# Group norm and attention on one core: two small statistics products and one wait of TensorE move

### What is the reference?

```
h = group_norm(x, 32 groups) * gn_w + gn_b
q, k, v = split(einsum('bchw,oc->bohw', h, qkv_w) + qkv_b, 3)
attn = softmax(einsum('bnc,bmc->bnm', q, k) / sqrt(512), axis=-1)
h = einsum('bnm,bmc->bnc', attn, v)
out = x + einsum('bchw,oc->bohw', h, proj_w) + proj_b
```

### Which lines change?

Both small products stand one tile of V later on PE: that of the means before tile 1 and no longer before tile 0, that of the variances before tile 3 and no longer before tile 2. On DVE `group_deviation` comes after the first two shifts and no longer before them; `rsqrt_seed` comes after `running_sum(0, 1)` and no longer after `p_lo_half(0, 0)`. In batch 15, `outputs_by_tile` no longer waits for all four pairs of the second half of P ahead of its first product; its first output tile (j = 0) waits at key tile m for pair m // 2. Nothing is added to the work or taken from it.

```diff
             def outputs_by_tile():
-                pe.wait_ge(p_lod, at(b, 2 * Q, 2 * Q))
                 for j in range(CT):
                     js = slice(j * P, (j + 1) * P)
                     for m in range(NT):
+                        if j == 0:
+                            pe.wait_ge(p_lod, at(b, 2 * Q, Q + m // 2 + 1))
                         mm = product(4 + j, (v_hi[:, m, js], v_lo[:, m, js]),
...
             for m in range(NT):
-                if nxt is not None and m == 0:
+                if nxt is not None and m == 1:
                     pe.wait_ge(s_out7, at(b, 4, 4))
                     group_mean_mm(pe, nxt, STAT_BANK)
-                if nxt is not None and m == 2:
+                if nxt is not None and m == 3:
                     group_var_mm(pe, nxt, STAT_BANK)
                 v_tile(m)
...
             running_max(1, 3)
-            if nxt is not None:
-                group_deviation(dve, nxt, STAT_BANK)
             shift(0, 0)
             shift(0, 1)
+            if nxt is not None:
+                group_deviation(dve, nxt, STAT_BANK)
             v_lo_half(0)
             running_sum(0, 0)
             p_lo_half(0, 0)
-            if nxt is not None:
-                rsqrt_seed(dve, nxt, STAT_BANK)
             shift(0, 2)
             v_lo_half(1)
             running_sum(0, 1)
+            if nxt is not None:
+                rsqrt_seed(dve, nxt, STAT_BANK)
             p_lo_half(0, 1)
```

More of the change, by code:

```diff
@@ L1000, in dve_batch @@
             running_max(1, 3)
+            shift(0, 0)
+            shift(0, 1)
             if nxt is not None:
                 group_deviation(dve, nxt, STAT_BANK)
-            shift(0, 0)
-            shift(0, 1)
             v_lo_half(0)
```

### What does the profiler show before the change?

How to read it: one execution, slowest core, us unless ns; L and a number is a source line. 1 busy time by engine, 2 the same in 40 slices (tenths; PEclk the granted TensorE clock), 3 DMA queues, 4 the chain that set the end, 5 groups by cost and what they waited for, 6 DMA issues and landing times.

```text
span 2047.8 us, 25723 instructions
## 1 busy us (share of the span) xinstructions
PE 2012.2 (98%) x8864; PEld 1659.3 (81%) x8864; DVE 1633.7 (80%) x2058; ACT 923.8 (45%) x1262; POOL 342.1 (17%) x324
## 2 busy tenths in 40 slices
PE   8999999999999999999999999999999999999998
PEld 6778888888888888888888888888888888888887
DVE  7688886978779687796978879787796877969776
ACT  6454344544435453444543445444354544445441
POOL 3030210302103030120302103021030301203010
PEclk8999999999999999999999999999999999999999
DMA  5322324223151330524223242231514304242231
GB/s 207 153 93 75 132 93 164 92 101 131 64 184 72 139 137 23 182 89 167 92 79 126 92 164 92 106 131 59 184 72 142 135 25 180 92 164 92 82 103 41
DMA packets 59160, 233.12 MB, mean 114 GB/s; under 512 B 3328, under 2 KB 3328, under 8 KB 50944
## 3 DMA queue, kind: packets, MB, share of 16 engines
q1 hardware_dynamic: 59008, 232.80, 30.9%
q0 software_dynamic: 128, 0.01, 0.0%
HBM read 192.43 MB, written 40.37 MB: 114 GB/s over the span
## 4 chain that ended last, share of the span: by engine, by line
PE 94%; DVE 4%; issue 1%; ACT 0%; DMA 0%; POOL 0%; DVEq 0%; SPq 0%; ACTq 0%; POOLq 0%
PE ps L353 31%; PE ps L354 31%; PE ps L355 31%; DVE acc L889 1%; DVE h_lo L311 1%; DVE bn L238 1%; DVE st L895 0%; PE ps L246 0%; DVE wm_lo L520 0%; PE ps L403 0%; DVE res L324 0%; DVE ws_lo L415 0%; DVE xs_b L330 0%; DMA raw<-in_qkv_w 0%; DVE msum L242 0%
## 5 line engine op out<-in xcount | busy, mean ns | idle before, releaser
L353 PE MATMUL ps<-pt_hi,v_hi 128*128 128x512 f32 x1024 | 399.1, 390 | 3.6 <-DVE pt_lo L913 2.5
L355 PE MATMUL ps<-pt_hi,v_lo 128*128 128x512 f32 x1024 | 399.1, 390 | 0.0
L354 PE MATMUL ps<-pt_lo,v_hi 128*128 128x512 f32 x1024 | 399.0, 390 | 0.0
L353 PE MATMUL ps<-g_hi,h_hi 128*128 128x512 f32 x896 | 348.5, 389 | 0.0
L354 PE MATMUL ps<-g_lo,h_hi 128*128 128x512 f32 x896 | 348.5, 389 | 0.0
L355 PE MATMUL ps<-g_hi,h_lo 128*128 128x512 f32 x896 | 348.5, 389 | 0.0
L1055 POOL PARTITION_ALL_REDUCE tot<-acc x32 | 58.4, 1829 | 1289.0 <-DVE acc L889 1228.1
L353 PEld LDWEIGHTS ps<-pt_hi,v_hi 128*128 128x128 f32 x1024 | 192.6, 188 | 44.6 <-DVE pt_lo L913 4.5
L355 PEld LDWEIGHTS ps<-pt_hi,v_lo 128*128 128x128 f32 x1024 | 192.6, 188 | 40.0
L354 PEld LDWEIGHTS ps<-pt_lo,v_hi 128*128 128x128 f32 x1024 | 192.5, 188 | 40.0
L889 DVE TENSOR_TENSOR acc<-acc,st 128x512 f32<-128x512 f32 x192 | 138.5, 721 | 86.2 <-ACT st L710 74.1
(11 more groups left out here) (121 smaller groups left out, 3169.7 us busy)
## 6 DMA issues: line engine op xcount, KB each, us to landing
res<-in_x SPq DMA_DIRECT2D x31, 1024.0 KB, 5.7
wm_hi<-wm_keep SPq DMA_DIRECT2D x15, 1792.0 KB, 7.4
wm_lo<-wm_keep SPq DMA_DIRECT2D x15, 1792.0 KB, 11.5
pv_hi<-pv_keep SPq DMA_DIRECT2D x16, 1536.0 KB, 6.4
pv_lo<-pv_keep SPq DMA_DIRECT2D x16, 1536.0 KB, 9.7
xs_b<-in_x SPq DMA_DIRECT2D x17, 1024.0 KB, 5.0
xs_a<-in_x SPq DMA_DIRECT2D x16, 1024.0 KB, 4.8
ob<-in_x SPq DMA_DIRECT2D x15, 1024.0 KB, 6.9
```

What stands on the lines that cost most here:

```text
L353: nc.tensor.matmul(ps[:, bank, :], lh, rh, start=first, stop=False, skip_group_check=seeded)
L354: nc.tensor.matmul(ps[:, bank, :], lh, rl, start=False, stop=False, skip_group_check=seeded)
L355: return nc.tensor.matmul(ps[:, bank, :], ll, rh, start=False, stop=last, skip_group_check=seeded)
```

### How long did it take before?

| what | us |
|---|---|
| median of 3 runs | 2044.82 |
| lowest and highest of them | 2044.63, 2049.97 |
| the profiled execution, its own time | 2049.52 |
| its span, first to last instruction | 2047.8 |
| PE busy | 2012.2 |
| DVE busy | 1633.7 |
| ACT busy | 923.8 |
| POOL busy | 342.1 |

### Faster or slower?

New time over old: 0.9914, so faster.

The change ran at 2029.79 us, the median of 6 runs (2028.25 to 2032.14), against 2046.3 us for the kernel before (6 runs, 2044.63 to 2050.57). The ratio is 0.9914, with a 95% interval of 0.9903 to 0.9926: 0.86% faster by the ratio (17.6 us), 16.5 us by the two medians, and clear of the 0.3% that can be told from no change. 2026.3 had been predicted, with a range of 2021 to 2036. The profiled execution of the change took 2028.25 us.

What follows compares the result with a forecast made beforehand. TensorE, busy 98% of the span, was taken as the bound. Terms of -18.6 + 4.5 - 4.4 = -18.5 us took the profiled 2049.52 to 2031.0; the runs' median lying 4.7 lower gave 2026.3, range 2021 to 2036.

Steps and rivals of the forecast that it cites:

- The means' product: Batches 1 to 14, PE: the wait for `msum` goes, 1.33 us each, 18.6 us gained.
- The cover of 0.6 us: Steady batches: despite shifts beside POOL taking 3.20 us, `vsum` and `vhalf` are written 0.6 us before PE needs them; no waits.
- The rule on the ports: DVE shifts beside POOL's reduction: the skill's full mutual exclusion doubted, since batch 15 showed only 0.85 us lost.
- the first rival: Shift and reduction exclude each other fully: pair takes 4.2 us, `vsum` late, 7 us given back, 2033; chance 0.12.
- POOL later: Newton steps and POOL's sum over partitions move 3.1 us later with `vhalf`; put at no cost to PE.
- Batch 0: `group_deviation` queues behind shifts awaiting POOL: tile 3 of V waits 5.8 us, slow clock 2.0; 4.5 us lost.
- Batch 15: Last half of O: the wait for P's low half and the slow clock after it both go; 4.4 us gained.
- The sum: Whole kernel: -18.6 + 4.5 - 4.4 = -18.5 us, giving a forecast of 2026.3 us.
- Slower rival: Tile 3 of V stalls every batch, `vsum` held up by POOL's first maximum, clock falls; about 2085 us; chance 0.04.
- 3: Rival: POOL's lateness reaches the next G, or V's tile 0 has its own wait; about 2045 us; chance 0.05.
- 4: Rival: batch 0 comes cheaper, the clock staying up or falling only part of the time; 2022 to 2025; chance 0.13.

Runs made afterwards that it cites:

- e2: The change with DVE's old order put back, only PE's two small products moved later; 2025.78 us (4 runs), 0.9887 of the kernel before.
- e3: The change with PE's old order put back (products before tiles 0 and 2), DVE's moves kept; 2064.67 us (1 run).
- e4: The change with `group_deviation` two steps later on DVE, behind the low half of V's tile 0 and the first addition; 2041.43 us (1 run).
- e6: The change with `group_deviation` and the seed put ahead of the shifts in batch 0 alone; 2025.21 us (1 run).
- e8: The change itself run again, unaltered; 2030.76 us (4 runs), 0.9905 of the kernel before.
- e1: The kernel before with only the wait by pairs in batch 15 added; 2045.17 us (1 run).
- e5: The change with `group_deviation` four steps later on DVE, behind the third shift; 2090.54 us (1 run).

### Why was the prediction right, step by step?

**The means' product.** Predicted 1.33 us a batch. V went from 23.82 (the middle of its 23.80 to 23.85) to 22.48 us, 1.34, in each of batches 1 to 14: 18.8 us against 18.6. e2 and e3 show that PE's moves do it.

**The cover of 0.6 us.** Predicted: shifts of 3.20 us beside POOL, `vsum` 0.6 us ahead of PE, `vhalf` likewise. The rows of the change have 3.20, 0.63 and no wait of tile 5, whose first product starts at 988.02, 0.65 us after `vhalf`. e4 ran through that cover and paid for what went beyond it. The row of batch 15 was the right one to take the price from, since it holds the same two instructions on the two engines in the same place.

**The rule on the ports.** The Trainium skill, "SBUF — State Buffer", section "Who interferes with whom", has it that the two engines shut each other out for a whole instruction. The trace does not bear that out for the whole reduction: the second shift, which takes 1.22 us alone, ended 0.33 us after it (980.79 against 980.46), so that most of this shift ran beside it. So the first rival did not come, and no part of its 7 us was lost. That the two shut each other out for a part of the reduction stays open, and the rows fit it. In the change the first shift began first and lost nothing; the reduction lost 0.80 us (2.58 where the earlier trace rows show 1.78) and the second shift 0.84 (timeline of DVE, shift by shift):

```profile
977.59 1.22 DVE L896 TENSOR_TENSOR st<-st,tot 128x1024 f32<-128x1024 f32 x1
978.73 2.06 DVE L896 TENSOR_TENSOR st<-st,tot 128x1024 f32<-128x1024 f32 x1
```

Before, the reduction began first, at 984.01, and lost nothing; one operation of `group_deviation` lost 0.77 us, and what came behind it ran at its usual pace though the reduction went on to 985.79:

```profile
984.12 0.95 DVE L257 TENSOR_TENSOR dsq<-dmean 128x16 f32<-128x16 f32 x1
985.11 0.18 DVE L259 SCALAR_TENSOR_TENSOR dvar<-bn,dsq 128x16 f32<-128x16 f32 x1
```

Why the loss is some 0.8 us each time, and where in the reduction it lies, no run shows.

**POOL later.** This is the step that failed, though it cost nothing. I let the Newton steps move by the 3.1 us of the seed. They began 13.96 us after the last product of S (973.70 to 987.66), against 13.03 before (979.83 to 992.86): 0.9 later, and 0.8 of that is the loss of the reduction, which I had not reckoned for POOL. What I overlooked stood in the row: before, POOL sat idle for 7.07 us after its second maximum, though `rstd` was written at 990.56 (timeline of DVE, below), 2.3 us ahead of the first step; now the same idle time is 7.21 us, and `rstd` is what ends it. So POOL had slack in which the later seed disappeared; what fills these 7 us no run shows.

```profile
990.39 0.17 DVE L272 TENSOR_SCALAR rstd<-vhalf 128x4 int32<-128x4 int32 x1
```

POOL's sum over the partitions did begin 3.2 us later in this batch, 36.03 us after the last product of S in place of 32.79, but not by the route that I gave: the Newton steps ended only 1.3 us later, and the idle time ahead of the sum grew from 8.83 to 10.78 us. In batches 1 to 14 the sum begins anywhere from 32.7 to 36.0 us before, and from 33.9 to 36.7 in e2, where the seed is at its old place, so this time says little about the seed. It cost nothing: the sum was done 1.0 us ahead of DVE's reciprocal.

```profile
1009.73 3.56 POOL L1061 PARTITION_ALL_REDUCE tot<-acc  x1 [10.78 <-issue]
```

ACT's `normalize`, which I thought would wait 1 to 2 us, starts without idle time:

```profile
999.62 2.36 ACT L300 ACTIVATE xs_a<-xs_a,hb,ha 128x1024 f32<-128x1024 f32 x2
```

**Batch 0.** Predicted 4.5 us lost, with 5.8 us of waiting and 2.0 of slow clock. V went from 25.78 to 31.19 us, 5.4 lost; the wait was 5.7, and the clock stood at 0.50 for 6.7 us: thirteen pitches of PE took 5.58 us (119.67 to 125.25) where 13 x 0.227 is 2.95, so 2.6 us went to it. The mechanism is shown by e6; the clock's term was 0.6 us too small, and the other 0.3 lies ahead of tile 3, which began 14.94 us after S (104.73 to 119.67) where 14.62 had been worked out. In e8 the loss was 4.7, so the clock's share differs between executions of the same kernel.

**Batch 15.** Predicted 4.4 us; 47.69 to 43.29 is 4.40, in the change and in e1.

**The sum** of what was measured is -18.8 + 5.4 - 4.4 = -17.8 us, against -18.5 predicted, and with e8's batch 0 it is the -18.5, which is chance to that digit. The ratio gives 17.6 us, with an interval of 15.1 to 19.8 (on 2046.3), and the medians differ by 16.5. The predicted level, 2026.3, was 3.5 us low: 18.5 against 16.5 is 2.0 of it, and the other 1.5 is that the kernel before came out at 2046.3 over six runs and not at the 2044.82 of the first three.

**Slower rival.** Its mechanism, a wait for `vsum` behind POOL's maximum, happened in batch 0 alone, as the rows had said. e5 brought such a wait into all batches by another route and took 2090.54, where 2085 had been worked out. That the two are close is in part chance: the stall cost 3.2 us a batch and not 2.5, the clock fell in five batches and not in all fourteen, and e5 also has what batch 0 loses and batch 15 gains. Of the other rivals, 3 did not come, since the stretch from O to the next end of S stays at 100.41 us, and 4 did not, since batch 0 lost more than forecast.

### What carries over to other kernels?

Look for a wait that recurs with the loop, and move the waiting instruction on its own engine behind work that is ready; whether the producer must move too is a question of its own, and here its move earned nothing and cost some 5 us in batch 0. When steps are reordered on an engine that waits for another, read the first and the last pass as well as the steady one: what filled a wait in batch 0 stood behind it afterwards. A stall can cost more than its length, as in batch 15 with 2.6 us of gap and 1.8 of slow clock, so a wait for all of something is worth splitting when only the first part is needed.

### What did the runs show of the hardware?

The same 2.9 us of idleness of PE, in e5, lowered the granted clock in five of fourteen batches and left it at 1.00 in nine; 2.47 us lowered it at the end of the kernel before, and 3.0 us left it up in e6. The length of a gap of this size does not say whether the clock falls. Behind these gaps and that of batch 0 of the change it stood at 0.50 for 3.3 to 6.7 us and cost 1.6 to 2.8 us.

Where a VectorE shift and a GpSimd reduction over the partitions overlap, both can be drawn out: 3.20 in place of 2.35 us for the pair of shifts, 2.58 in place of 1.78 for the reduction. In these rows the loss was some 0.8 us on a side and did not last for the whole overlap. The five small operations of `group_deviation`, which ran beside the reduction before, got 0.7 us back when they moved out of its way: 0.99 us (980.71 to 981.70 in the change) in place of 1.69, nearly all of it in the one operation `dsq`, 0.18 in place of 0.95.

After that reduction GpSimd did not start its next small operation for 6.8 to 7.8 us in batches 1 to 14 of the kernel before, though its input had been written about 2 us or more earlier.
